# Eight-core cross-attention layers: order of two evictions against two weight roundings, and the place of a bias add

## Chip, cores and metric

The kernel runs on all 8 cores of one Trainium2 chip. The time is the device time of the slowest core in microseconds (us). Each core computes 128 of the 1024 rows of the output (batch 4, 256 rows each, two halves), and no core waits for another.

## Reference

```python
def _cross_attention(q_in, kv_in, wq, bq, wk, bk, wv, bv, wo, bo, bias_k, bias_v):
    qh = (q_in @ wq + bq).reshape(b, q_len, H, K)          # H, K = 16, 128
    kh = (kv_in @ wk + bk).reshape(b, t, H, K)             # kv_in: 256 x 256
    vh = (kv_in @ wv + bv).reshape(b, t, H, K)
    kh = concatenate([kh, bias_k], axis=1)                 # a learned 257th key
    vh = concatenate([vh, bias_v], axis=1)
    weights = softmax(einsum('bqhk,bthk->bhqt', qh, kh) / sqrt(K))
    ctx = einsum('bhqt,bthk->bqhk', weights, vh).reshape(b, q_len, H * K)
    return ctx @ wo + bo
x = x + _cross_attention(layer_norm(x), ctx, layer 1 weights)
x = x + _cross_attention(layer_norm(x), ctx, layer 2 weights)
x = x + gelu(layer_norm(x) @ w_fc1 + b_fc1) @ w_fc2 + b_fc2
# then one grouped attention: 32 query heads of 8 over 8 key/value heads, on the same ctx
k = ctx @ Wk + bk; v = ctx @ Wv + bv; ...
return layer_norm(softmax(q k / sqrt(8) + mask) v @ Wo + bo + x) * gamma + beta
```

## The kernel before

Each core holds its 128 rows of x and the whole context of its batch. The 32 heads of the two layers are taken in 16 groups of two heads (G = 0 to 15, `NG` = 8 groups a layer). For each group there is a key job and a value job ("K", J and "V", J, with J the number of the group), which project the context, a query, scores, the softmax, the turning of the probabilities, the value sums and an output product. Products of keys, values, scores and output are made from operands that are cut into a high part (rounded to fp32r) and a low part (the rest), as three matmuls (`three`, lines 998 to 1000): hence a job of 256 columns is 12 matmuls.

Every engine has a program of its own, written out by hand as loops over G, and each runs its instructions in the order written. Semaphores tie them together. What matters here:

- **ScalarE** (`act`) rounds weights (`weights_hi(J)`, line 568, 128x1024, both halves of a job), rounds keys, queries and outputs out of PSUM, takes the exponentials (`exps`, line 605) and evicts the turned probabilities (`turned_out(G)`, line 613, PTb to PT). `early_splits(G)` says which job's weights are rounded in group G: job G + 3 in groups 1 to 7 (so 9 in group 6 and 10 in group 7), and jobs 13, 14 and 15 in groups 8, 10 and 11. Jobs 11 and 12 (`LATE_SPLITS`) are rounded behind group 7.
- **GpSimd** (`pool`) makes the low part of the weights (`split_wkv(J)`, line 416), once ScalarE's rounding is there, and the row of biases for the values (`value_row`, line 408). Behind the splits of jobs 9 and 10 its program has the learned keys of layer 2, split 11 and `deviation(1)` (line 434), the power -0.5 of the variance of layer 2's normalization; then split 12. It also spreads the keys of the grouped attention (`grouped_keys`), behind split 13.
- **VectorE** (`dve`) takes the row maximum of the scores (`row_max`, line 751), normalizes the probabilities (`normalize`, lines 756 to 763), makes the low parts of keys, queries and outputs (lines 769, 776, 785), of the output weights (line 792), adds the value row (`value_out`, line 744) and does the normalizations of x (line 796 to 807). Between the layers its order is: `moments(1)`, value add 9, `normal(1)` (needs GpSimd's deviation), low keys 10, value add 10, its half of the turned x (line 812), low keys 11.
- **TensorE** (`pe`) takes, for a group G: query G + 1, value sums G - 1 (line 1093), the jobs of the group, the transposes of the probabilities (line 1079), scores G + 1, output product G - 1. Behind group 7: value sums 7, K9, output 7, V9, K10, V10, the transposes of x (line 1123), K11, query 8, V11, scores 8. A key job J waits for the low keys of job J - 1 and the low weights of J. In group 8 it also projects the context for the grouped attention into Vb (line 1167); the value job of group 9, V12, writes the same bank and waits for the semaphore `kvn_ready`, which VectorE's bias add of that projection (line 871) raises.
- **SyncE** loads the weights in rings of three; the load of job J waits until job J - 3 has been split and its value row made.

The change touches the group loop of ScalarE (lines 657 to 664) and that of VectorE (lines 846 to 871).

Of the kernel before, what the change touches and what calls it, by code (L numbers as in the profile page):

```python
# [14 lines left out]
ALU = mybir.AluOpType  # L15
# [4 lines left out]
P = 128  # L20
# [4 lines left out]
TC = S // P  # L25
# [6 lines left out]
NG = H // HG  # L32
# [34 lines left out]
R_BO, R_B2, R_GAMMA, R_BETA, R_BKV = 0, 2 * D, 3 * D, 4 * D, 5 * D  # L67
KVW = 2 * KVH * HD
NROWS = R_BKV + KVW
# [6 lines left out]
def key_value_jobs(G):  # L76


    if G < NG - 1:
        return [("V", G + 1), ("K", G + 2)], [], [], [], []  # L80
    if G == NG - 1:
        return [("V", 8)], [("K", 9)], [("V", 9), ("K", 10), ("V", 10)], [("K", 11)], [("V", 11)]
    order = [("K", 12), ("V", 12), ("K", 13), ("V", 13), ("K", 14), ("K", 15), ("V", 14), ("V", 15)]
    return [order[G - NG]], [], [], [], []


def early_splits(G):

    if G < NG:
        return [G + 3] if G else []  # L90
    return {8: [13], 10: [14], 11: [15]}.get(G, [])
# [14 lines left out]
def build(nc, first_d, wkv_d, wq_d, wo_d, rows_d, mask_d, w1_d, w2_d, gw_d, gmask_d, out_d):  # L106
    with ExitStack() as es:
        def sb(name, shape, dt=F32):
            return es.enter_context(nc.sbuf_tensor(name, shape, dt))
# [4 lines left out]
        def bank(name, shape):  # L114
            return es.enter_context(nc.psum_tensor(name, shape, F32))

        def sem(name):
            return es.enter_context(nc.semaphore(name))

        def sems(name, n):  # L120
# [5 lines left out]
        rows = sb("rows", [P, NROWS])  # L126
# [33 lines left out]
        kvn, kn_hi = sb("kvn", [P, TC, KVW]), sb("kn_hi", [P, TC, KVH * HD], F32R)  # L160
# [31 lines left out]
        Kb, Vb = bank("Kb", [P, HG, S]), bank("Vb", [P, TC, GC])  # L192
# [8 lines left out]
        first_in, first_in1, rows_in = sem("first_in"), sem("first_in1"), sem("rows_in")  # L201
# [23 lines left out]
        gkv_done, kvn_ready, kn_hi_done, kn_lo_done = (  # L225
            sem(n) for n in ("gkv_done", "kvn_ready", "kn_hi_done", "kn_lo_done"))
# [313 lines left out]
        def _(act):  # L540
# [36 lines left out]
            def query_hi(G):  # L577
                layer, g = divmod(G, NG)
                act.wait_ge(q_done, G + 1)

                if G >= 2:
                    act.wait_ge(scored, G - 1)
                for h in range(HG):
                    ins = act.activation(Qh[G % 2][:, h, :], Qb[:, h * Q:(h + 1) * Q], ACT.Identity,
                                         bias=col(layer, g * HG + h))
                ins.then_inc(q_hi, 1)

            def output_hi(G):
                layer, g = divmod(G, NG)
                act.wait_ge(pv_done, G + 1)  # L590

                if G >= 2:
                    act.wait_ge(wo_done, G - 1)
                for h in range(HG):

                    ins = act.activation(Oh[G % 2][:, h, :], Ob[:, h * Q:(h + 1) * Q], ACT.Identity,
                                         bias=col(layer, C_LV + g * HG + h))
                ins.then_inc(o_hi, 1)

            def exps(G):  # L600
                act.wait_ge(max_done, G + 1)

                act.wait_ge(p_turned, G)
                for h in range(HG):
                    act.activation(prob[:, h, :], Sb[h][:, 0:T1], ACT.Exp, bias=nmax[:, h:h + 1],  # L605
                                   accum_out=sums[:, h:h + 1]).then_inc(exp_done, 1)
# [31 lines left out]
            for G in range(GROUPS):  # L638
                mid, before, late, turning, last = key_value_jobs(G)
                exps(G)  # L640
                if G % NG < NG - 1:
                    query_hi(G + 1)
                if G % NG:
                    output_hi(G - 1)
                if 0 < G < LAST:
                    output_weights_hi(G)
                if G == 0:
                    value_weights_hi(2)
                    key_weights_hi(3)
                for kind, J in mid:  # L650
                    if kind == "K":
                        key_hi(J)
                if G == 0:
                    turned_out(G)
                    output_weights_hi(G)
                    value_weights_hi(3)
                if G < NG:
                    for J in early_splits(G):
                        weights_hi(J)
                if G:  # L660
                    turned_out(G)
                if G >= NG:
                    for J in early_splits(G):
                        weights_hi(J)
                if G == NG - 1:
                    output_hi(G)
                if G == NG - 1:
                    weights_hi(LATE_SPLITS[0])
                    key_hi(9)
                    key_hi(10)  # L670
                    h_turned(1, NCOL + C_LS, NCOL + C_LO)
                    weights_hi(LATE_SPLITS[1])
                    key_hi(11)
                    query_hi(NG)
# [61 lines left out]
        def _(dve):  # L736
# [9 lines left out]
            def row_max(G):  # L746
                dve.wait_ge(scored, G + 1)

                dve.wait_ge(exp_done, HG * G)
                for h in range(HG):  # L750
                    ins = dve.tensor_reduce(nmax[:, h:h + 1], Sb[h][:, 0:T1], AX.X, ALU.max, negate=True)  # L751
                ins.then_inc(max_done, 1)
# [91 lines left out]
            for G in range(GROUPS):  # L844
                mid, before, late, turning, last = key_value_jobs(G)
                row_max(G)
                if G == 0:
                    key_weights_lo(2)
                normalize(G)
                if G % NG < NG - 1:  # L850
                    query_lo(G + 1)
                if G % NG:
                    output_lo(G - 1)
                early, after = ("V", "K") if G < NG - 1 else ("K", "V")
                for kind, J in mid:
                    if kind == early:
                        (key_lo if kind == "K" else value_out)(J)
                if 0 < G < LAST:
                    output_weights_lo(G)
                if G == 0:  # L860
                    key_weights_lo(3)
                for kind, J in mid:
                    if kind == after:
                        (key_lo if kind == "K" else value_out)(J)
                if G == 0:
                    output_weights_lo(G)
                if G == NG:
                    dve.wait_ge(gkv_done, 1)
                    dve.wait_ge(rows_in, 16)
                    row = rows[:, R_BKV:NROWS].rearrange("p (o c) -> p o c", o=1).to_broadcast([P, TC, KVW])  # L870
                    dve.tensor_tensor(kvn[:, :, :], Vb[:, :, 0:KVW], row, ALU.add).then_inc(kvn_ready, 1)
                if G % NG == NG - 1:
                    n = G // NG + 1
                    if G < LAST:
                        output_lo(G)
                    else:

                        dve.wait_ge(pv_done, G + 1)
                        dve.tensor_scalar(Of[:, 1, :], Qb[:, 0:Q], col(1, C_LV + H - 1), None, ALU.add).then_inc(o_lo, 1)
                    for kind, J in before:  # L880
                        (key_lo if kind == "K" else value_out)(J)
                    dve.wait_ge(wo_done, G + 1)
                    if G < LAST:
                        add_residual(n, Wb[:, 0:D])
                        moments(n)
                    else:
                        moments(n, Wb[:, 0:D])
                        dve.wait_ge(x_new, n)
                    for kind, J in late[:1]:
                        (key_lo if kind == "K" else value_out)(J)  # L890
                    normal(n)
                    for kind, J in late[1:]:
                        (key_lo if kind == "K" else value_out)(J)
                    if G == NG - 1:
                        h_turned_half(1, NCOL + C_LS, NCOL + C_LO)
                    else:
                        h_turned_half(2, C_MLP, C_MLP + KC)
                if G == NG - 1:
                    for kind, J in turning:
                        (key_lo if kind == "K" else value_out)(J)  # L900
                    query_lo(NG)
                    for kind, J in last:
                        (key_lo if kind == "K" else value_out)(J)
# [509 lines left out]
```

## Time and profile before

| | us |
|---|---|
| median of 2 runs (lowest, highest) | 160.75 (159.61, 161.88) |
| the profiled execution | 160.07 |
| its span, core 6, the slowest | 158.3 |
| spans of the other cores | 156.6 to 157.3 |
| TensorE busy (matmul) | 148.9 |
| ScalarE, VectorE, GpSimd busy | 104.9, 103.9, 80.0 |

The profile is of one execution on its slowest core. A row of a timeline gives the start in us from the span's start, the length, the engine, the line of the kernel, the instruction with output and input by their names in the program, and in brackets the idle time of the engine before it and what ended it. On one engine a row can start before the recorded end of the row above it, as the instructions are pipelined. The granted clock of TensorE is 1.00 through the work of this core.

### The profile page before, as it was taken

To read this page: it belongs to the slowest core of one execution; us is meant where nothing else is said; L and a number is where in the kernel's file an instruction comes from. 1 tells how busy PE (TensorE), PEld (TensorE's weight loads), DVE (VectorE), ACT (ScalarE), POOL (GpSimd) and SP (SyncE) were. 2 spreads that over 40 slices of the span, in tenths; PEclk is the share of its full clock that TensorE was granted. 3 is DMA by queue.
4 is the path that set the end of the run, shared out by engine and by line. 5 is a ranking of instruction groups with operands and counts; after the bars stand their busy time and mean duration, and the time that the engine had idled before them with its cause. 6 is when DMAs were issued, how large, how long until landed. Compare 5 with 4: busy or idle time off the path is not lost.

```text
span 158.3 us, 3631 instructions; the slowest of 8 cores (156.6 to 158.3 us)
## 1 busy us (share of the span) xinstructions
PE 148.9 (94%) x1248; PEld 137.3 (87%) x1248; DVE 103.9 (66%) x327; ACT 104.9 (66%) x289; POOL 80.0 (51%) x85
## 2 busy tenths in 40 slices
PE   6999995999999999999999999999999999699990
PEld 5689995999999998899998999999998998476750
DVE  0368976768768687375679677967734008999953
ACT  3156856695875959516475887686527857999930
POOL 4136651651724638974539475991005999900001
PEclk9999999999999999999999999999999999999998
DMA  4999999996763849780983444059300000000000
GB/s 137 227 295 326 335 299 341 327 330 198 281 232 120 317 132 320 257 256 2 267 269 103 133 81 160 28 178 298 126 0 4 0 0 2 2 4 0 4 0 33
DMA packets 8946, 25.42 MB, mean 161 GB/s; under 512 B 1120, under 2 KB 1376, under 8 KB 8672
## 3 DMA queue, kind: packets, MB, share of 16 engines
q1 hardware_dynamic: 8928, 25.19, 50.0%
q8 instruction: 10, 0.16, 0.4%
q14 instruction: 8, 0.07, 0.1%
HBM read 25.05 MB, written 0.13 MB: 159 GB/s over the span
## 4 chain that ended last, share of the span: by engine, by line
PE 64%; DMA 11%; ACT 11%; DVE 5%; issue 3%; SPq 2%; POOL 2%; POOLq 0%; ACTq 0%; DVEq 0%
PE Ob L1093 8%; DMA wqo_ring<-wo_dram 6%; PE Qb L1056 6%; DMA wkv_ring<-wkv_dram 5%; ACT wqo_ring L711 5%; PE PTb L1079 4%; PE Kb L998 3%; PE Kb L999 3%; PE Vb L998 3%; PE Kb L1000 3%; PE Vb L1000 3%; PE Vb L999 3%; PE Wb L998 2%; PE Sb L998 2%; PE Wb L999 2%
## 5 line engine op out<-in xcount | busy, mean ns | idle before, releaser
L416 POOL TENSOR_TENSOR wkvl<-wkv_ring,wkvh 128x1024 fp32r<-128x1024 f32 (+1 forms) x15 | 32.4, 2157 | 38.2 <-ACT wkvh L568 35.0
L605 ACT ACTIVATE prob<-Sb,nmax 128x257 f32<-128x257 f32 x32 | 14.9, 472 | 11.8 <-DVE nmax L751 11.7
L547 ACT ACTIVATE keys_hi<-Kb 128x512 fp32r<-128x512 f32 x16 | 9.6, 601 | 15.2 <-PE Kb L1000 12.2
L1093 PE MATMUL Ob<-PT,values 128*128 128x128 f32 x124 | 16.9, 278 | 2.0 <-ACT PT L613 1.9
L998 PE MATMUL Vb<-wkvh,cTl 128*128 128x256 f32 x60 | 17.9, 299 | 0.0
L1093 PEld LDWEIGHTS Ob<-PT,values 128*128 128x128 f32 x124 | 15.1, 192 | 2.7 <-ACT PT L613 2.6
L998 PE MATMUL Kb<-cTh,wkvl 128*128 128x256 f32 x60 | 17.4, 290 | 0.0
L1056 PE MATMUL Qb<-hT,wqo_ring 128*128 128x128 f32 x128 | 16.9, 275 | 0.0
L999 PE MATMUL Kb<-cTl,wkvh 128*128 128x256 f32 x60 | 16.9, 281 | 0.0
L1000 PE MATMUL Kb<-cTh,wkvh 128*128 128x256 f32 x60 | 16.8, 280 | 0.0
L999 PE MATMUL Vb<-wkvl,cTh 128*128 128x256 f32 x60 | 16.8, 280 | 0.0
L1000 PE MATMUL Vb<-wkvh,cTh 128*128 128x256 f32 x60 | 16.8, 279 | 0.0
L711 ACT ACTIVATE wqo_ring<-wqo_ring,gnmax 128x256 f32<-128x256 f32 x32 | 15.8, 502 | 0.4 <-DVE gnmax L928 0.3
L1056 PEld LDWEIGHTS Qb<-hT,wqo_ring 128*128 128x128 f32 x128 | 15.8, 191 | 0.1
L769 DVE TENSOR_TENSOR keys_lo<-Kb,keys_hi 128x512 fp32r<-128x512 f32 x16 | 11.0, 689 | 6.3 <-ACT keys_hi L547 6.3
L756 DVE RECIPROCAL rsum<-sums 128x2 f32<-128x2 f32 x16 | 2.7, 166 | 16.8 <-ACT prob L605 16.8
L408 POOL TENSOR_TENSOR vrow<-wkv_ring 128x256 f32<-128x256 f32 x16 | 12.3, 768 | 2.4 <-DMA wkv_ring<-wkv_dram 2.4
L434 POOL TENSOR_TENSOR rstd<-rstd,minus_half 128x1 f32<-128x1 f32 x4 | 2.5, 632 | 20.6 <-DVE rstd L800 20.6
L568 ACT ACTIVATE wkvh<-wkv_ring 128x1024 fp32r<-128x1024 f32 x12 | 12.7, 1055 | 0.0
L751 DVE TENSOR_REDUCE nmax<-Sb 128x1 f32<-128x257 f32 x32 | 11.9, 414 | 0.3 <-PE Sb L1000 0.3
L998 PEld LDWEIGHTS Kb<-cTh,wkvl 128*128 128x128 f32 x60 | 11.3, 188 | 0.3 <-issue 0.2
L999 PEld LDWEIGHTS Vb<-wkvl,cTh 128*128 128x128 f32 x60 | 11.3, 189 | 0.0
(203 smaller groups left out, 443.4 us busy)
## 6 DMA issues: line engine op xcount, KB each, us to landing
wkv_ring<-wkv_dram SPq DMA_DIRECT2D x12, 768.0 KB, 6.4
wqo_ring<-wq_dram SPq DMA_DIRECT2D x16, 256.0 KB, 6.1
wqo_ring<-wo_dram SPq DMA_DIRECT2D x16, 256.0 KB, 6.0
wkv_ring<-w_dram SPq DMA_DIRECT2D x2, 1024.0 KB, 9.3
wkv_ring<-wkv_dram SPq DMA_DIRECT2D x7, 256.0 KB, 8.1
wkv_ring<-wkv_dram SPq DMA_DIRECT2D x2, 512.0 KB, 8.1
rows<-rows_dram SPq DMA_DIRECT2D x1, 704.0 KB, 9.8
gw<-gw_dram SPq DMA_DIRECT2D x1, 640.0 KB, 7.0
```

What stands on the lines that cost most here:

```text
L408: pool.tensor_tensor(vrow[J % SPLIT_KV][:, :], raw[:, NKV:NKV + GC], raw[:, NKV + GC:NPKV], ALU.subtract).then_inc(vrow_ready, 1)
L416: pool.tensor_tensor(wkvl[i][:, part], wkv[J % RAW_KV][:, part], wkvh[i][:, part].bitcast(F32), ALU.subtract).then_inc(wkv_lo, 1)
L568: act.activation(wkvh[J % SPLIT_KV][:, :], wkv[J % RAW_KV][:, 0:NKV], ACT.Copy).then_inc(wkv_hi, 1)
L605: act.activation(prob[:, h, :], Sb[h][:, 0:T1], ACT.Exp, bias=nmax[:, h:h + 1], accum_out=sums[:, h:h + 1]).then_inc(exp_done, 1)
L711: act.activation(p, p, ACT.Exp, scale=-1.0, bias=gnmax[:, k, g:g + 1], accum_out=gsum[:, k, g:g + 1]).then_inc(g_exp, 1)
L751: ins = dve.tensor_reduce(nmax[:, h:h + 1], Sb[h][:, 0:T1], AX.X, ALU.max, negate=True)
L769: dve.tensor_tensor(keys_lo[:, i:i + HG, 0:S], Kb[:, :, :], keys_hi[:, i:i + HG, 0:S].bitcast(F32), ALU.subtract).then_inc(k_lo, 1)
L998: pe.matmul(out, w_lo, m_hi, start=first, stop=False)
L999: pe.matmul(out, w_hi, m_lo, start=False, stop=False)
L1000: return pe.matmul(out, w_hi, m_hi, start=False, stop=final)
L1056: ins = pe.matmul(Qb[:, h * Q:(h + 1) * Q], wk_at(wq[G % RAW_QO], kc, h), hT[:, kc, :], start=(kc == 0), stop=(kc == KC - 1))
L1093: ins = pe.matmul(out, values[:, G % RING, t, h * K:(h + 1) * K], PT[G % 2][:, h, t, :], start=(t == 0), stop=(t == TC - 1))
```

## The change

On ScalarE, the order "round the next weights, then evict the turned probabilities" is turned round for groups 6 and 7; groups 8 and up had the other order already, groups 1 to 5 keep theirs. On VectorE, the bias add of the grouped projection moves from the end of group 8 to behind the row maximum of group 9. No instruction is added or taken away.

```diff
@@ ScalarE, for G in range(GROUPS)
-                if G < NG:
+                if G < NG - 2:
                     for J in early_splits(G):
                         weights_hi(J)
                 if G:
                     turned_out(G)
-                if G >= NG:
+                if G >= NG - 2:
                     for J in early_splits(G):
                         weights_hi(J)
@@ VectorE, for G in range(GROUPS)
                 row_max(G)
+                if G == NG + 1:
+                    dve.wait_ge(gkv_done, 1)
+                    dve.wait_ge(rows_in, 16)
+                    row = rows[:, R_BKV:NROWS].rearrange("p (o c) -> p o c", o=1).to_broadcast([P, TC, KVW])
+                    dve.tensor_tensor(kvn[:, :, :], Vb[:, :, 0:KVW], row, ALU.add).then_inc(kvn_ready, 1)
                 if G == 0:
                     key_weights_lo(2)
                 normalize(G)
...
-                if G == NG:
-                    dve.wait_ge(gkv_done, 1)
-                    dve.wait_ge(rows_in, 16)
-                    row = rows[:, R_BKV:NROWS].rearrange("p (o c) -> p o c", o=1).to_broadcast([P, TC, KVW])
-                    dve.tensor_tensor(kvn[:, :, :], Vb[:, :, 0:KVW], row, ALU.add).then_inc(kvn_ready, 1)
```

ScalarE, the end of group 6 and the whole of the place in group 7, as it stands before (-) and after (+); `PT` is the eviction, `wkvh` the rounding of weights, `woh` that of output weights, `Oh` that of the value sums.

```order
 L547 ACTIVATE keys_hi<-Kb 128x2x256 [waits scored,k_done]
+L613 ACTIVATE PT<-PTb 128x512 [waits pv_done,p_turned]
 L568 ACTIVATE wkvh<-wkv_ring 128x1024 [waits v_done,k_done,wkv_in0]
-L613 ACTIVATE PT<-PTb 128x512 [waits pv_done,p_turned]
 L605 ACTIVATE prob,sums<-Sb,nmax 128x257 [waits p_turned,max_done]
...
 L574 ACTIVATE woh<-wqo_ring 128x512 [waits wo_done,wo_in1]
+L613 ACTIVATE PT<-PTb 128x512 [waits pv_done,p_turned]
 L568 ACTIVATE wkvh<-wkv_ring 128x1024 [waits v_done,k_done,wkv_in1]
-L613 ACTIVATE PT<-PTb 128x512 [waits pv_done,p_turned]
 L596 ACTIVATE Oh<-Ob,first 128x128 [waits wo_done,pv_done]
```

In both groups the eviction, which waits for TensorE's transposes (`p_turned`), now stands ahead of the rounding of job 9 or 10, which doesn't.

VectorE, from the low keys of job 12 to the normalization of group 9; `kvn` is the bias add, `nmax` the row maximum.

```order
 L769 TENSOR_TENSOR keys_lo<-Kb,keys_hi 128x2x256 [waits k_hi]
 L792 TENSOR_TENSOR wol<-wqo_ring,woh 128x512 [waits wo_hi]
-L871 TENSOR_TENSOR kvn<-Vb,rows 128x256 [waits rows_in,gkv_done]
-L751 TENSOR_REDUCE nmax<-Sb 128x1 [waits exp_done,scored]
-L751 TENSOR_REDUCE nmax<-Sb 128x1
+L751 TENSOR_REDUCE nmax<-Sb 128x1 [waits exp_done,scored]
+L751 TENSOR_REDUCE nmax<-Sb 128x1
+L851 TENSOR_TENSOR kvn<-Vb,rows 128x256 [waits rows_in,gkv_done]
 L756 RECIPROCAL rsum<-sums 128x2 [waits exp_done]
 L761 TENSOR_SCALAR prob,row_sum<-prob,rsum 128x256 [waits rsum_done]
```

The add changes places with the two halves of the row maximum and keeps its waits. The orders of TensorE, GpSimd and SyncE are the same before and after.

## Rows read from the trace of the kernel before

**Rows 1.** The chain that ended last, shares of the span by engine.
```profile
PE 64%; DMA 11%; ACT 11%; DVE 5%; issue 3%; SPq 2%; POOL 2%; POOLq 0%; ACTq 0%; DVEq 0%
```

**Rows 2.** Timeline of TensorE, groups 6 and 7: start, length, instruction, idle before.
```profile
57.51 0.60 PE L1079 MATMUL PTb<-identity,prob 128*128 128x128 f32 x4
...
59.12 0.28 PE L999 MATMUL Wb<-wol,Oh 128*128 128x256 f32 x1
59.24 0.28 PE L1000 MATMUL Wb<-woh,Oh 128*128 128x256 f32 x1
59.79 1.16 PE L1093 MATMUL Ob<-PT,values 128*128 128x128 f32 x8 [0.26 <-ACT PT L613]
...
62.19 0.60 PE L1079 MATMUL PTb<-identity,prob 128*128 128x128 f32 x4
```

**Rows 3.** Timeline of ScalarE in groups 6 and 7.
```profile
58.20 1.05 ACT L568 ACTIVATE wkvh<-wkv_ring 128x1024 fp32r<-128x1024 f32 x1
59.15 0.59 ACT L613 ACTIVATE PT<-PTb 128x512 f32<-128x512 f32 x1
59.72 0.48 ACT L605 ACTIVATE prob<-Sb,nmax 128x257 f32<-128x257 f32 x1
...
62.02 1.05 ACT L568 ACTIVATE wkvh<-wkv_ring 128x1024 fp32r<-128x1024 f32 x1
62.97 0.59 ACT L613 ACTIVATE PT<-PTb 128x512 f32<-128x512 f32 x1
```

**Rows 4.** Timeline of GpSimd: splits of jobs 9 and 10, and the deviation.
```profile
59.33 2.37 POOL L416 TENSOR_TENSOR wkvl<-wkv_ring,wkvh 128x1024 fp32r<-128x1024 f32 x1 [2.74 <-ACT wkvh L568]
...
63.15 2.37 POOL L416 TENSOR_TENSOR wkvl<-wkv_ring,wkvh 128x1024 fp32r<-128x1024 f32 x1 [0.75 <-ACT wkvh L568]
...
69.72 0.54 POOL L434 TENSOR_TENSOR rstd<-rstd,minus_half 128x1 f32<-128x1 f32 x1
```

**Rows 5.** Timeline of VectorE: normalization of group 7, and between the layers.
```profile
61.38 0.48 DVE L761 TENSOR_SCALAR_CACHE_REDUCE prob<-prob,rsum 128x256 f32<-128x256 f32 x1
...
68.64 0.15 DVE L800 TENSOR_SCALAR rstd<-mv 128x1 f32<-128x1 f32 x1
...
70.29 0.60 DVE L807 TENSOR_SCALAR xn<-first,mv,rstd 128x128 f32<-128x128 f32 x2 [0.85 <-POOL rstd L434]
70.81 0.68 DVE L769 TENSOR_TENSOR keys_lo<-Kb,keys_hi 128x512 fp32r<-128x512 f32 x1
```

**Rows 6.** Timeline of TensorE: last transpose of x, start of K11.
```profile
71.34 0.27 PE L1123 MATMUL Ob<-identity,xn 128*128 128x128 f32 x1
71.64 0.36 PE L998 MATMUL Kb<-cTh,wkvl 128*128 128x256 f32 x1
```

**Rows 7.** Timeline of VectorE from the bias add on, group 9.
```profile
81.16 0.41 DVE L871 TENSOR_TENSOR kvn<-Vb,rows 128x256 f32<-128x256 f32 x1
81.49 0.74 DVE L751 TENSOR_REDUCE nmax<-Sb 128x1 f32<-128x257 f32 x2
83.33 0.17 DVE L756 RECIPROCAL rsum<-sums 128x2 f32<-128x2 f32 x1 [1.09 <-ACT prob L605]
...
85.37 0.87 DVE L792 TENSOR_TENSOR wol<-wqo_ring,woh 128x512 fp32r<-128x512 f32 x1
```

**Rows 8.** Line 792, 80 to 110 us: shortest, median, longest duration in ns.
```profile
L792 DVE TENSOR_TENSOR wol<-wqo_ring,woh x6: 679/681/868, 80.6 to 106.6; 128x512 fp32r<-128x512 f32 x6
```

**Rows 9.** Timeline of TensorE in group 9: V12's first matmul, the transposes.
```profile
82.44 0.37 PE L998 MATMUL Vb<-wkvh,cTl 128*128 128x256 f32 x1
...
84.47 0.66 PE L1079 MATMUL PTb<-identity,prob 128*128 128x128 f32 x4 [0.37 <-DVE prob L761]
```

**Rows 10.** Timeline of ScalarE in group 9: exponentials, eviction.
```profile
82.27 0.48 ACT L605 ACTIVATE prob<-Sb,nmax 128x257 f32<-128x257 f32 x1 [0.51 <-DVE nmax L751]
...
85.17 0.60 ACT L613 ACTIVATE PT<-PTb 128x512 f32<-128x512 f32 x1 [0.32 <-PE PTb L1079]
```

**Rows 11.** Busy time by stretch, last one: PE, PEld, DVE, ACT, POOL, granted clock, DMA.
```profile
157.00:158.30 1.30, 0.00 (x0) 0.00 (x0) 0.00 (x0) 0.00 (x0) 0.00 (x0) 0.58 0.30 101
```

## The prediction

> **What bounds the kernel now.** The chain that ended last runs 64% through TensorE [rows 1], and nearly all waiting of the other engines is hidden under its matmuls, so an edit counts only where it moves one of the few moments at which TensorE waits. I read TensorE's timeline around the edits for such moments, then ScalarE's, GpSimd's and VectorE's for what feeds them. A number behind a name is its group or job: K10 is key job 10, V10 value job 10.
>
> First place, groups 6 and 7. The value sums of group 6 start at 59.79, behind output products that start 0.12 apart, the last at 59.24. They could have begun at 59.36, so 0.43 is lost, put down to ScalarE's eviction of the turned probabilities [rows 2]. That eviction stands at 59.15 behind the rounding of job 9 (58.20, 1.05 long), although its transposes had started at 57.51 [rows 2, 3]. This wait the edit goes for.
>
> Second, GpSimd. It can split a job only when ScalarE has rounded it: job 9 at 59.33, job 10 at 63.15, each 0.08 behind the rounding's end (58.20 + 1.05; 62.02 + 1.05). From 63.15 on none of its rows shows idle time (split 10, value row, learned keys, split 11, value row) up to the reciprocal deviation at 69.72 [rows 3, 4]. VectorE had the variance ready at 68.64 + 0.15 = 68.79 [rows 5], so the deviation is 0.93 late already, because of what is queued ahead of it. Behind it hang the normalized x (70.29, waiting for GpSimd) and, next on VectorE, the low keys of job 10 (70.81 to 71.50) [rows 5]. K11 on TensorE needs these: it starts at 71.64, while the transpose before it started at 71.34 [rows 6] and the step is 0.11. **So K11 is tied to ScalarE's rounding of job 10 by a chain without slack, through GpSimd and VectorE.** The chain of waits does not say so (it runs through TensorE's own row here); adding up the rows does.
>
> Third place, group 9. TensorE turns its probabilities at 84.47 after 0.37 idle, waiting for VectorE's normalization [rows 9]; that follows the exponentials (82.27, 0.51 idle, waiting for the row maximum [rows 10]), and the row maximum (81.49) stands right behind the grouped bias add (81.16) [rows 7].
>
> **The change, part by part.**
> Group 6 on ScalarE: an eviction of 0.59 goes ahead of a rounding of 1.05. An instruction starts 0.10 before the recorded end of the one before it (58.20 + 1.05 = 59.25 against 59.15 [rows 3]), so the steps are 0.49 and 0.95. An eviction follows the start of its transposes by 0.70 (84.47 to 85.17 [rows 9, 10]), here 58.21. It takes that place, ends at 58.80 instead of 59.74, and the value sums find TensorE still busy: 0.43 saved. The rounding of job 9 moves 0.5 to 58.70, its split to 59.83; split and value row are done near 62.9 and K9, which needs the split, stands behind the value sums of group 7. The exponentials of group 7 keep 59.72: 58.70 + 0.95 = 59.65 is just early enough.
>
> Group 7 on ScalarE: here it would be free at 62.02, but the eviction that now stands first waits for transposes. They started at 62.19 [rows 2]. With the 0.43 saved TensorE would be there at 61.76, but the normalization ends at 61.38 + 0.48 = 61.86 [rows 5]; TensorE follows a release by 0.05 (59.15 + 0.59 = 59.74 against 59.79 [rows 2, 3]), so they start at about 61.92. Then the eviction at 61.92 + 0.70 = 62.62 and the rounding of job 10 at 62.62 + 0.49 = 63.11 instead of 62.02: **1.09 later**. Bounds: 0.95, if the eviction follows its transposes by only 0.56; 1.36, if the transposes keep 62.19. The eviction itself gains only 62.97 - 62.62 = 0.35.
>
> Split 10 then starts at 63.11 + 1.05 + 0.08 = 64.24, and all behind it moves along: deviation at 70.81, normalized x at 71.38, low keys at 71.90 to 72.58, K11 at 72.73. TensorE arrives there about 0.4 earlier than before and waits some 1.7 in all, two transposes within it. What TensorE won in groups 6 and 7 ends in this wait, since K11 never depended on it. Query 8, behind K11, needs the turned x, which VectorE writes some 1.0 after the low keys (73.6); K11's twelve matmuls of 0.12 last until 74.2, so nothing is added. SyncE's loads of jobs 12 and 13 wait for value rows 9 and 10 and go out 0.5 and 1.1 later; no wait of ScalarE for a transfer shows near here, so I count nothing. First part: **+1.09**.
>
> Group 9 on VectorE: the bias add (a step of 0.33, 81.16 to 81.49) goes behind the row maximum. The maximum starts at 81.16, the exponentials 0.33 earlier at 81.94, and with them normalization, low query and low output. TensorE's idle 0.37 [rows 9] is more than that, so all of it passes: **-0.33**. The add runs at 81.82 to 82.23, in the 1.09 in which VectorE waits for the exponentials [rows 7]. V12 waits for it and starts at 82.44 [rows 9], 0.2 of cover. Bounds: 0, if the add ends past 82.75 and V12 pushes the transposes back by all of it; -0.37, if the whole idle goes.
>
> One row speaks against the cover: the subtraction at 85.37 took 0.87, and its median is 0.68 [rows 7, 8]; GpSimd was busy beside it. If the add, which now lies beside split 13, stretched by the same 0.19, V12 would start 0.04 later, and the transposes, due at 84.14, would still find TensorE just done: nothing lost. The Trainium skill (GPSIMD Engine Reference, section 8, Key points) says that GpSimd shares its SBUF interfaces with VectorE, with contention for VectorE instructions "with two SBUF inputs". The subtraction has two such inputs; the add has one, its other is in PSUM. By that rule the add keeps its 0.41, and the sum is the same.
>
> Sum: +1.09 - 0.33 = +0.76. The profiled execution took 160.07 us at a span of 158.3: 160.07 + 0.76 = **160.8 us**. The median shown, 160.75, is of two runs 2.3 apart (159.61 and 161.88), with the profiled execution near the lower; against that median my forecast looks like nothing, against the profiled execution it is 0.5% slower. About 2% (3.2 us) is what a measurement of this kernel can tell from no change.
>
> **Rivals.**
> A, the edits gain as they read: the eviction's 0.43 and the add's 0.33 pass and the late rounding costs nothing, because GpSimd's row has slack that I don't see. For it: TensorE's idle at both places is real. Against it: no idle from 63.15 to 69.72 and VectorE waiting at its end. It decides where the rounding of job 10 comes less than 0.3 late. 160.07 - 0.76 = 159.3.
> B, the first part as forecast and the second gives nothing, since V12 waits for the moved add: 160.07 + 1.09 = 161.2.
> C, clearly slower: the new wait of 1.7 makes the chip halve TensorE's clock. Granted are 1.00, the 2.4 GHz level, through all waits of the middle (the longest under 1 us), and 0.58 in the last stretch, in which TensorE no longer worked [rows 11]. If K11, V11 and the scores of group 8 (30 matmuls 0.12 apart, 3.6 us) ran at half of it, they would take 3.6 more: 164.4. It decides only if a wait broken by two transposes counts as standing still. The Trainium skill (TensorE: Matmul & The Clock Gate, Part 1) tells of the same drop to 1.2 GHz after idleness; the rows show it only at the end.
> D, the edits do nothing to the end, as both lie off the path on the slowest core: 160.1.
>
> **How the numbers follow.** Forecast 0.67, A 0.12, B 0.11, D 0.08, C 0.02. The range takes in D and B and, below, part of A and the spread of single runs: 159.7 to 161.9. Only C ends over 2% slower: 0.02. A is 0.5% faster, so faster by over 2% has 0.01, within 2% 0.97.
>
> **What would show it.** Right: value sums 6 start without idle; GpSimd idles about 1.3 before split 10 and then has no gap up to the deviation; K11 starts 13.0 behind the exponentials of group 7 instead of 11.9; TensorE has a new wait of some 1.5 around the transposes of x; its 0.37 in group 9 is nearly gone, and the add lies between row maximum and reciprocal. Wrong: K11 still comes 11.9 or less behind those exponentials, or the wait in group 9 stays.

## The result, and the profile after

The changed kernel is slower by a small and clear amount: the ratio to the kernel before is 1.0045, 95% interval 1.0034 to 1.0055. At 160 us that is +0.72 us, 0.54 to 0.88. The medians over all executions, 160.59 and 159.94 us, include some near 175 us in which part of the chip showed a lower granted clock; without these, as in the ratio, they are 160.42 and 159.71. The profiled execution took 160.49 us, with a span of 158.7 on core 2.

All rows of after below are of that core. It does not start at the same moment as the core shown of before, so places are compared by their distance from one event that the change leaves alone, the first exponential of group 7 on ScalarE (59.72 in [rows 3]); in every run of this case it comes 6.50 or 6.51 behind that of group 6.

ScalarE's timeline in groups 6 and 7 after the change:

```profile
57.73 0.59 ACT L613 ACTIVATE PT<-PTb 128x512 f32<-128x512 f32 x1
58.21 1.06 ACT L568 ACTIVATE wkvh<-wkv_ring 128x1024 fp32r<-128x1024 f32 x1
59.26 0.48 ACT L605 ACTIVATE prob<-Sb,nmax 128x257 f32<-128x257 f32 x1
...
62.15 0.60 ACT L613 ACTIVATE PT<-PTb 128x512 f32<-128x512 f32 x1 [0.83 <-PE PTb L1079]
62.64 1.05 ACT L568 ACTIVATE wkvh<-wkv_ring 128x1024 fp32r<-128x1024 f32 x1
```

In group 6 the eviction costs the rounding 0.5. In group 7 ScalarE now stands idle for 0.83, waiting for the transposes with a rounding behind it that could have run. The rounding starts 3.38 behind the exponentials, against 62.02 - 59.72 = 2.30 in [rows 3].

GpSimd's timeline, from split 9 to the deviation:

```profile
59.34 2.40 POOL L416 TENSOR_TENSOR wkvl<-wkv_ring,wkvh 128x1024 fp32r<-128x1024 f32 x1 [3.23 <-ACT wkvh L568]
61.70 0.73 POOL L408 TENSOR_TENSOR vrow<-wkv_ring 128x256 f32<-128x256 f32 x1
63.77 2.40 POOL L416 TENSOR_TENSOR wkvl<-wkv_ring,wkvh 128x1024 fp32r<-128x1024 f32 x1 [1.34 <-ACT wkvh L568]
66.12 0.74 POOL L408 TENSOR_TENSOR vrow<-wkv_ring 128x256 f32<-128x256 f32 x1
66.80 0.22 POOL L425 CAST keys_hi<-lk 128x32 fp32r<-128x32 f32 x1
67.10 0.24 POOL L427 TENSOR_TENSOR keys_lo<-lk,keys_hi 128x32 fp32r<-128x32 f32 x1
67.31 2.41 POOL L416 TENSOR_TENSOR wkvl<-wkv_ring,wkvh 128x1024 fp32r<-128x1024 f32 x1
69.66 0.75 POOL L408 TENSOR_TENSOR vrow<-wkv_ring 128x256 f32<-128x256 f32 x1
70.35 0.57 POOL L434 TENSOR_TENSOR rstd<-rstd,minus_half 128x1 f32<-128x1 f32 x1
```

The idle time before split 10 has grown from 0.75 to 1.34, and from there on no row has an idle time, as in [rows 4]. The deviation starts 70.35 - 59.26 = 11.09 behind the exponentials; it was 10.00.

VectorE between the layers:

```profile
67.82 0.15 DVE L800 TENSOR_SCALAR rstd<-mv 128x1 f32<-128x1 f32 x1
67.93 0.69 DVE L744 TENSOR_TENSOR values<-Vb,vrow 128x512 f32<-128x512 f32 x1
70.95 0.60 DVE L807 TENSOR_SCALAR xn<-first,mv,rstd 128x128 f32<-128x128 f32 x2 [2.33 <-POOL rstd L434]
71.47 0.69 DVE L769 TENSOR_TENSOR keys_lo<-Kb,keys_hi 128x512 fp32r<-128x512 f32 x1
```

The variance was ready at 67.97, sooner than before by the same clock (8.71 against 9.07 behind the exponentials), and VectorE then waits 2.33 for GpSimd, where it waited 0.85 [rows 5].

TensorE at the value sums of group 6, the transposes of group 7, and around the transposes of x:

```profile
58.90 1.05 PE L1093 MATMUL Ob<-PT,values 128*128 128x128 f32 x8
...
61.45 0.66 PE L1079 MATMUL PTb<-identity,prob 128*128 128x128 f32 x4
...
71.44 0.30 PE L1123 MATMUL Qb<-identity,xn 128*128 128x128 f32 x1 [0.86 <-DVE xn L807]
71.61 0.33 PE L1123 MATMUL Ob<-identity,xn 128*128 128x128 f32 x1
72.30 0.36 PE L998 MATMUL Kb<-cTh,wkvl 128*128 128x256 f32 x1 [0.36 <-DVE keys_lo L769]
```

The value sums have lost their wait: they start 0.36 before the exponentials, not 0.07 behind them. K11 starts 72.30 - 59.26 = 13.04 behind them, where it was 11.92 [rows 3, 6]. So TensorE won 0.43 at one place and, measured from the same event, had lost 1.12 some 13 us further on. The gain isn't to be subtracted from the loss; it is swallowed by it.

Group 9, VectorE's rows first, then TensorE's:

```profile
81.82 0.75 DVE L751 TENSOR_REDUCE nmax<-Sb 128x1 f32<-128x257 f32 x2
82.49 0.42 DVE L851 TENSOR_TENSOR kvn<-Vb,rows 128x256 f32<-128x256 f32 x1
83.66 0.17 DVE L756 RECIPROCAL rsum<-sums 128x2 f32<-128x2 f32 x1 [0.76 <-ACT prob L605]
```

```profile
83.10 0.37 PE L998 MATMUL Vb<-wkvh,cTl 128*128 128x256 f32 x1
84.81 0.66 PE L1079 MATMUL PTb<-identity,prob 128*128 128x128 f32 x4
```

The add lies in VectorE's wait, which fell from 1.09 to 0.76 [rows 7]. V12 keeps its distance from K11 (83.10 - 72.30 = 10.80, before 82.44 - 71.64 = 10.80 [rows 6, 9]), and the transposes come 12.51 behind K11, not 12.83: 0.32 won, and their wait is gone.

Both together, 1.12 - 0.32 = +0.80, agree with the measured difference of 0.72, 0.54 to 0.88. Nothing of size comes behind them: from the transposes of group 9 to TensorE's last matmul it is 68.33 us before and 68.28 after (median over the cores), and between 68.27 and 68.35 in every kernel below. The chain that ended last has changed in the same direction:

```profile
PE 46%; issue 19%; POOL 17%; ACT 8%; DVE 4%; DMA 3%; POOLq 0%; SPq 0%; DVEq 0%
```

GpSimd has 17% of it, against 2% before [rows 1], although it did the same work in the same order. These are shares of the whole span and name no place; the distances above do.

### The profile page after: what moved, and what is told of

It reads as the page before. It is cut to its first block, busy times and chain, and to the rows that moved or that the text cites. A ratio compares the mean times of both kernels' runs of the same rounds, so it can differ in the third digit from the quotient of the medians.

```text
span 158.7 us, 3631 instructions; the slowest of 8 cores (157.2 to 158.7 us)
## 1 busy us (share of the span) xinstructions
PE 148.3 (93%) x1248; PEld 136.9 (86%) x1248; DVE 104.5 (66%) x327; ACT 105.0 (66%) x289; POOL 80.0 (50%) x85
## 4 chain that ended last, share of the span: by engine, by line
PE 46%; issue 19%; POOL 17%; ACT 8%; DVE 4%; DMA 3%; POOLq 0%; SPq 0%; DVEq 0%
POOL wkvl L416 11%; PE Qb L1056 5%; ACT wqo_ring L711 5%; POOL vrow L408 5%; PE Ob L1093 4%; DMA first<-first_dram 3%; PE PTb L1079 2%; PE Kb L998 2%; PE Kb L1000 2%; PE Kb L999 2%; PE Sb L998 2%; PE Vb L998 2%; PE Vb L1000 1%; PE Vb L999 1%; PE Sb L1000 1%
## 5 line engine op out<-in xcount | busy, mean ns | idle before, releaser
L613 ACT ACTIVATE PT<-PTb 128x512 f32<-128x512 f32 x16 | 9.5, 595 | 3.1 <-PE PTb L1079 3.1
```

## The experiments

The theory (G): the rounding of job 10, late on ScalarE, pushes GpSimd's gapless row, and with it the deviation, x's normalization and K11. Rivals: the loss comes from ScalarE's or VectorE's own later work (S); the gains are real and the loss has another cause (A); the moved add gains nothing (B). Two numbers are taken from the one traced execution of each kernel: K11 behind the first exponential of group 7, and the transposes of group 9 behind K11. They are differences of starts, median over the eight cores (the cores of one run agree to 0.05 or better). e9 and e10, further down, leave work out and were run only once and twice, so they have no ratio and are read from their traces alone.

| kernel | K11 behind exponentials 7 | transposes 9 behind K11 | both, against before | ratio to before, interval |
|---|---|---|---|---|
| before | 11.93 | 12.83 | | 1 |
| after | 13.04 | 12.50 | +0.78 | 1.0045, 1.0034 to 1.0055 |
| e1 evictions only | 13.03 | 12.83 | +1.10 | 1.0083, 1.0051 to 1.0116 |
| e2 add only | 11.93 | 12.50 | -0.33 | 0.9975, 0.9946 to 1.0005 |
| e3 eviction 6 only | 12.09 | 12.83 | +0.16 | 1.0003, 0.9964 to 1.0043 |
| e4 eviction 7 only | 13.25 | 12.83 | +1.32 | 1.0085, 1.0052 to 1.0119 |
| e5 after, deviation first | 12.73 | 12.51 | +0.48 | 1.0016, 0.9990 to 1.0042 |
| e6 before, deviation first | 11.79 | 12.84 | -0.13 | 0.9990, 0.9964 to 1.0015 |
| e7 eviction 6, add, deviation | 11.80 | 12.50 | -0.46 | 0.9938, 0.9907 to 0.9970 |
| e8 e7, learned keys later | 11.44 | 12.51 | -0.81 | 0.9943, 0.9921 to 0.9964 |
| e11 e8 without eviction 6 | 11.78 | 12.51 | -0.47 | 0.9962, 0.9938 to 0.9985 |

### The parts alone: e1, e2, e3, e4

e1 has only the ScalarE part of the change, e2 only the VectorE part. e3 and e4 turn the order in one group:

```diff
 e3: eviction first in group 6 only
-                if G < NG:
+                if G < NG and G != NG - 2:
...
-                if G >= NG:
+                if G >= NG or G == NG - 2:
 e4: eviction first in group 7 only
-                if G < NG:
+                if G < NG - 1:
...
-                if G >= NG:
+                if G >= NG - 1:
```

> The evictions of groups 6 and 7 ahead of the roundings, the bias add left where it was. Theory G (the late rounding of job 10 goes through GpSimd's queue to K11): K11 starts 13.0 us behind the exponentials of group 7 (before 11.9), the wait in group 9 stays as before, +1.09 us against before, ratio 1.0068. Rival S (the loss is not from GpSimd but from ScalarE's own later work, or from VectorE): the time is lost at another instruction than K11, and K11 comes 11.9 or less behind the exponentials. Rival A (two independent gains, and something else made the kernel late): about -0.4 us.

Measured: K11 13.03 behind, +1.10 against the +1.09 forecast; ratio 1.0083, whose interval holds 1.0068. The wait in group 9 is as before. Rivals A and S fall: with the add out of the way nothing is gained, and the loss is at K11. By which engine it gets there, e5 and e10 test.

> The bias add behind the row maximum of group 9, the evictions left where they were. Theory: transposes of group 9 come 12.5 us behind K11 instead of 12.8, -0.33 us, ratio 0.9979. Rival B (V12 waits for the add, nothing gained): ratio 1.000, and V12 starts later behind its value sums than 0.81 us.

Measured: 12.50, -0.33, and V12 stays 10.80 behind K11. The ratio of 0.9975 cannot be told from 1 by itself (its interval reaches 1.0005); the trace shows the gain, 12.50 or 12.51, on every core. Rival B falls.

> Only the eviction of group 7 ahead of the rounding of job 10; group 6 and the add as before. Theory G: TensorE's transposes of group 7 keep their place, so the rounding comes about 1.36 later, with it split 10, the deviation and K11 (13.3 behind the exponentials of group 7): +1.36 us, ratio 1.0085, the worst of the four. Rival A: a gain of about 0.14 in the value sums of group 7 and nothing lost, ratio 0.999.

Measured: the rounding of job 10 3.60 behind the exponentials (before 2.29), K11 13.25, +1.32. So the harm of the change comes from group 7, and eviction 6 makes it smaller by 0.21, as it brings the transposes of group 7 forward. The deviation and K11 move by the same amounts in these runs: +1.10 and +1.10 in e1, +1.32 and +1.32 in e4.

> Only the eviction of group 6 ahead of the rounding of job 9; group 7 and the add as before. Theory G: the value sums of group 6 start without a wait, the rounding of job 10 comes about 0.2 sooner behind the exponentials of group 7; split 10 starts as soon as value row 9 is made, 0.25 sooner, and K11 11.7 instead of 11.9 behind those exponentials: -0.25 us, ratio 0.9984. Rival A (TensorE's own gain counts): -0.43 us, ratio 0.9973. Rival S: no gain, or a loss of the 0.5 by which the rounding of job 9 is late.

This forecast failed. The rounding came sooner (1.94) and split 10 too (3.13 instead of 3.43), but K11 came later, 12.09. GpSimd's rows, here of the slowest core, core 1, and VectorE's beside them:

```profile
62.45 0.73 POOL L408 TENSOR_TENSOR vrow<-wkv_ring 128x256 f32<-128x256 f32 x1
63.14 2.84 POOL L416 TENSOR_TENSOR wkvl<-wkv_ring,wkvh 128x1024 fp32r<-128x1024 f32 x1
```

```profile
62.59 1.13 DVE L792 TENSOR_TENSOR wol<-wqo_ring,woh 128x512 fp32r<-128x512 f32 x1
```

Split 10 took 2.84 instead of 2.37 [rows 4], and the subtraction for the output weights 1.13 instead of 0.68 [rows 8]. They lie on each other, and the value row before the split lies on the subtraction's start. In the kernel before, that subtraction fell into GpSimd's 0.75 of idle time.

### Is it GpSimd's queue? e5, e6

Both change one order on GpSimd, in the kernel after and in the one before:

```diff
-            split_wkv(11)
-            deviation(1)
+            low part of wkv 11 only
+            deviation(1)
+            value_row(11)
```

> The changed kernel with one order changed on GpSimd: the deviation stands ahead of value row 11 instead of behind it. Theory G: the deviation comes 0.70 sooner (one value row), and K11 with it, 12.3 instead of 13.0 behind the exponentials of group 7: -0.70 us against the changed kernel, so a ratio to before of 1.0045 - 0.0044 = 1.000. Rival S (the wait at K11 is for something else): the same time as the changed kernel, 1.0045.

The deviation came 0.70 sooner (10.40 instead of 11.10 behind the exponentials), but K11 only 0.31. VectorE's row for the normalization of x says where the rest went:

```profile
71.11 0.99 DVE L810 TENSOR_SCALAR xn<-first,mv,rstd 128x128 f32<-128x128 f32 x2 [1.64 <-POOL rstd L434]
```

0.99 for two instructions that took 0.60, beside the value row which now stands behind the deviation. The direction speaks for G and against S, the size waits for e10.

> The kernel before with the deviation ahead of value row 11 on GpSimd. Theory: GpSimd's row was only 0.19 later than TensorE's own (K11 at 71.64 instead of one step of 0.11 behind the transpose at 71.34), so of the 0.70 by which the deviation is sooner only 0.19 come through: ratio 0.9988. Were K11 tied to GpSimd alone, it would be -0.70, ratio 0.9956; were it not tied at all, 1.000.

Measured: K11 11.79, -0.14 (0.19 forecast), with the deviation 0.69 sooner. VectorE's and ScalarE's rows on core 1 say what holds K11 there:

```profile
69.17 1.00 DVE L810 TENSOR_SCALAR xn<-first,mv,rstd 128x128 f32<-128x128 f32 x2 [0.17 <-POOL rstd L434]
70.23 0.69 DVE L772 TENSOR_TENSOR keys_lo<-Kb,keys_hi 128x512 fp32r<-128x512 f32 x1
```

```profile
69.60 0.60 ACT L550 ACTIVATE keys_hi<-Kb 128x512 fp32r<-128x512 f32 x1 [3.16 <-PE Kb L1003]
```

The low keys of job 10 start 0.03 behind the end of ScalarE's rounding of those keys (69.60 + 0.60), which follows K10 on TensorE; the normalization, stretched to 1.00 as in e5, had ended at 70.17. So K11 still starts 0.84 behind the low keys, as in every run (0.82 to 0.84), but they no longer wait for GpSimd. In the kernel before, GpSimd's row was the later of the two by only 0.14: a sooner deviation gains no more than that, and a later one counts in full (e1, e4).

### Two engines in each other's way: e9, e10

```diff
 e9: e3, VectorE, low part of output weights 7
+                w = 16 if G == NG - 1 else HG * D
-                dve.tensor_tensor(wol[...][:, :], wo[...], ...
+                dve.tensor_tensor(wol[...][:, 0:w], wo[...][:, 0:w], ...
 e10: e5, GpSimd, value row 11
+                w = 16 if J == 11 else GC
```

> The kernel with eviction 6 only, and the low part of output weights 7 on VectorE (two SBUF operands, 1.14 us there and beside split 10 of 2.85) cut to 16 of 512 columns; this leaves out the rest of that low part. Contention theory: split 10 is stretched by that instruction alone and falls back from 2.85 to about 2.40; K11 comes 0.45 sooner, 11.64 instead of 12.09 behind the exponentials of group 7. Rival (split 10 is long for another reason, such as transfers or the value row just before it): 2.85 and 12.09 stay.

Measured, GpSimd and VectorE of the slowest core, core 3:

```profile
61.07 0.72 POOL L408 TENSOR_TENSOR vrow<-wkv_ring 128x256 f32<-128x256 f32 x1
61.76 2.37 POOL L416 TENSOR_TENSOR wkvl<-wkv_ring,wkvh 128x1024 fp32r<-128x1024 f32 x1
```

```profile
61.21 0.61 DVE L793 TENSOR_TENSOR wol<-wqo_ring,woh 128x16 fp32r<-128x16 f32 x1
```

Split 10 is back at 2.37 and K11 at 11.63 (11.64 forecast). That settles e3. The second fence has more in it: an instruction on 16 columns took 0.61. It started at 61.21, while GpSimd's value row ran, and ended at 61.82, 0.03 behind the row's end. All eight cores show 0.61 or 0.62. It did not run slowly, it was held up. With 512 columns, in e3, the subtraction ends 0.54 behind the row's end (63.72 against 63.18), so most of its own 0.68 lies behind the row, and split 10 is held up in turn.

> The changed kernel with the deviation ahead of value row 11, and that value row cut to 16 of 256 columns; this leaves out the rest of it. Contention theory: the normalized x on VectorE, 0.99 beside the value row, falls back to 0.60, and K11 comes 12.33 instead of 12.73 behind the exponentials of group 7. Rival (the deviation reached VectorE in another way, or x's normalization is slow for another reason): 0.99 and 12.73 stay.

Measured: K11 12.34, the normalization back at 0.60. With the value row out of the way e5's forecast is met: against the changed kernel the deviation is 0.68 sooner and K11 0.70. That the deviation's place on GpSimd sets K11 in the changed kernel is thereby shown.

### A version that beats both: e7, e8, e11

e7 joins eviction 6, the moved add and e5's order on GpSimd. e8 adds one step, and e11 takes eviction 6 out of e8:

```diff
 e8: e7, GpSimd
-            learned_keys(1)
             low part of wkv 11 only
             deviation(1)
+            learned_keys(1)
             value_row(11)
```

> The parts that should gain, together: eviction of group 6 ahead of the rounding of job 9, group 7 as before, the add behind the row maximum, the deviation ahead of value row 11. Theory: GpSimd's row is no longer the later one, TensorE's gain of 0.4 passes through the place of K11, with 0.19 from K11's own wait and 0.33 from the add: -0.9 us, ratio 0.9943. Rival (the gains share one wait and don't add up): -0.5 us, 0.997.

The trace has -0.46, half of the -0.9 forecast: both collisions, that of e3 (0.47 in split 10) and that of e5 (0.4 in the normalization), are in it. The measured ratio, 0.9938, is lower than the trace accounts for (0.9971, just outside the interval). No cause was found for the rest: e8, with more gain in its trace, measured no lower.

> The kernel with eviction 6, the add and the deviation ahead of value row 11, and the learned keys of layer 2 put behind the deviation too. Theory G: the deviation comes another 0.50 sooner (the learned keys' two instructions), GpSimd's row is then earlier than TensorE's, and K11 starts one step behind the transposes of x, 11.4 us behind the exponentials of group 7 (11.80 without this step, 11.93 before): -0.5 - 0.33 = -0.84 us against before, ratio 0.9947. If TensorE waits for something else there, K11 stays at 11.8 and the ratio is 0.997.

Measured: K11 11.44, ratio 0.9943 (0.9947 forecast). TensorE around the transposes of x, now without a wait, on core 3:

```profile
70.09 0.27 PE L1126 MATMUL Qb<-identity,xn 128*128 128x128 f32 x1
70.20 0.27 PE L1126 MATMUL Ob<-identity,xn 128*128 128x128 f32 x1
70.34 0.36 PE L1001 MATMUL Kb<-cTh,wkvl 128*128 128x256 f32 x1
```

and GpSimd's deviation, from 67.86 to 68.41, with the two cheap instructions of the learned keys between it and the value row, so that the normalization (68.45, 0.60 long) is not stretched:

```profile
67.86 0.55 POOL L434 TENSOR_TENSOR rstd<-rstd,minus_half 128x1 f32<-128x1 f32 x1
68.36 0.22 POOL L425 CAST keys_hi<-lk 128x32 fp32r<-128x32 f32 x1
68.66 0.25 POOL L427 TENSOR_TENSOR keys_lo<-lk,keys_hi 128x32 fp32r<-128x32 f32 x1
68.86 0.78 POOL L408 TENSOR_TENSOR vrow<-wkv_ring 128x256 f32<-128x256 f32 x1
```

Split 10 still took 2.84 here, so the collision of e3 is not gone; it no longer reaches K11. The low keys wait for ScalarE's rounding of them, not for GpSimd:

```profile
69.50 0.69 DVE L772 TENSOR_TENSOR keys_lo<-Kb,keys_hi 128x512 fp32r<-128x512 f32 x1 [0.45 <-ACT keys_hi L550]
```

> The same as e8 but with eviction 6 back behind the rounding of job 9. Theory G: TensorE's own row is 0.4 later without that eviction, K11 at 11.76 behind the exponentials of group 7, -0.17 - 0.33 = -0.50 us, ratio 0.9969. So the eviction of group 6 is worth 0.35 only once GpSimd's row is out of the way.

Measured: 11.78, ratio 0.9962. Eviction 6 is worth 0.34 once GpSimd's row is out of the way; alone, in e3, it cost 0.16. e8 is faster than both kernels, by 0.6% than the one before.

## Why the prediction was right, point by point

- **What bounds the kernel.** That K11 hangs on ScalarE's rounding of job 10 through GpSimd and VectorE held. Between the changed kernel and e10 the deviation moved by 0.68 and K11 by 0.70. The chain was said to have no slack; in the direction of a delay it has none (e1, e4), and in the other it gives 0.14 (e6).
- **Group 6.** 0.43 saved at the value sums, measured 0.43. That it would be swallowed at K11 held.
- **Group 7.** The transposes at 61.92 are 2.20 behind the exponentials; measured 2.19. The eviction at 2.90, measured 2.89; the rounding 1.09 late, measured 1.08. The term at K11, +1.09, measured +1.11. The upper bound, 1.36 with the transposes at their old place, is e4: 1.32.
- **The new wait at TensorE.** Some 1.5 was named as the mark. By starts it is 1.0 ahead of the transposes of x (the last matmul of V10 starts at 70.31) and 0.6 between them and K11. TensorE came there 0.34 sooner (70.31 - 59.26 = 11.05 against 71.11 - 59.72 = 11.39), not 0.4.
- **Group 9.** -0.33, measured -0.33 (e2). V12 did not move, so the 0.2 of cover was enough; the add took 0.42 beside split 13, against 0.41, and not the 0.19 more that the subtraction's row allowed for. That is what the Trainium skill's rule on two SBUF inputs (GPSIMD Engine Reference, section 8, Key points) gave for it.
- **What it missed.** Two instructions side by side were weighed only for the add. Put off by 0.5 with split 9, GpSimd's value row 9 (61.70 to 62.43) now lies on the start of VectorE's subtraction for output weights 7: 1.14 instead of 0.68.

```profile
61.84 1.14 DVE L792 TENSOR_TENSOR wol<-wqo_ring,woh 128x512 fp32r<-128x512 f32 x1
```

  Nothing waited for it (value add 8 came 0.46 late behind it and its users later still), so the sum did not change. That it cost nothing here was luck: in the expectations of e3, e5 and e7 the same omission made the sizes wrong, and in e3 the sign.
- **The rivals.** A is excluded by e1 and B by e2. D, no effect, is excluded by the ratio's interval. C, a fallen clock, did not come: the granted clock is 1.00 in the stretch with the new waits, 69 to 73 us, whose columns are those of [rows 11]:

```profile
69.00:73.00 4.00, 2.78 (x22) 2.39 (x21) 2.05 (x5) 1.82 (x3) 1.92 (x3) 1.00 0.46 174
```

- **A wait that was misread.** For C the prediction took the longest wait of TensorE in the middle of the kernel before to be under 1 us. The same core has an unbroken one of 1.63, and the granted clock is 1.00 in the stretch with it (26 to 28 us) and behind it (28 to 34 us):

```profile
27.68 1.16 PE L1093 MATMUL Ob<-PT,values 128*128 128x128 f32 x8 [1.63 <-ACT PT L613]
```

  So the kernel before already spoke against C at a wait of this length. A longer one ended otherwise: on core 7 of the traced execution of e2 the same wait was 2.48, and the granted clock of the stretch from 30 to 32 us was 0.50, the lower of its two levels. On these two cores ScalarE had stood idle for 2.30 and 3.13 for a transfer of output weights just before. On the other cores of the kernel before this wait of TensorE is 0.17 to 0.75. It differs from core to core, and it is larger than anything that the change moves; no run tried to shorten it.
- **The time.** 160.8 us came from the profiled execution, 160.07. The larger set of runs puts the kernel before at 159.71 and the changed one at 160.42, a rise of 0.71 (0.72 by the ratio) for the 0.76 that was forecast. So the level was taken a little too high and the difference was right to 0.05. The 2% below which a difference was said not to be told from no change was too wide: the interval of the ratio is 0.2% wide.

## What to carry to other kernels

An instruction put ahead of another on an in-order engine costs what it waits, not only what it takes, and the bill goes to whoever needs the instruction behind it. Follow that one through every queue until a row with idle time takes the delay up: here a delay of 1.1 us ran through GpSimd and VectorE into TensorE, while the gain that could be seen, 0.43 at the value sums, came to nothing. And when VectorE and GpSimd are both busy, moving one against the other changes durations: before counting a shift as won, look which of their instructions it puts side by side.

## What the runs showed of the hardware

VectorE and GpSimd hold each other up for whole instructions, at a size that I had not expected. VectorE's subtraction with both operands in SBUF takes 0.68 alone and 1.13 when it starts inside a value row; a split that GpSimd has next in line takes 2.84 instead of 2.37 (e3). Cut to 16 columns the subtraction still takes 0.61, until the value row it met has ended, and the split takes 2.37 (e9). The normalization of x, one SBUF tensor and two scalars per row, goes from 0.60 to 0.99 beside a value row (e5; the first of its two instructions takes 0.74 and ends 0.08 behind the row) and back to 0.60 with the row cut (e10). An instruction of VectorE that reads PSUM and one SBUF tensor showed nothing of the kind: the add beside split 13 took 0.42 against 0.41.

The Trainium skill (SBUF — State Buffer, section "SBUF: two separate sides") describes an exclusive lock on a pair of ports that the two engines share. VectorE takes part in it with an instruction in a 2-port perf mode, or with one that has two SBUF inputs while GpSimd's reads SBUF. The one that starts first holds the pair for its whole instruction, and the other is blocked. For the subtraction the traces agree: 0.61 for 16 columns is a wait until the other's end, and not a slower stream. The normalization has one SBUF tensor as its input; whether it ran in such a perf mode no trace here shows.
